# Attention and mixture of experts: maxima turned by VectorE, output copied by ScalarE and scaled by GpSimd

## What was changed

The values are placed, and the output scaled, by GpSimd instead of ScalarE and VectorE. VectorE turns the maxima itself in blocks of 32 x 32 and writes them to `shift`; four DMAs instead of one bring a group's to the query stack; the sign is taken by a term of -1.0 on the key side. The output is turned into a bank of `ps_t` at step 5 instead of a slot of `ps_s` at step 3; ScalarE copies `ps_out` after the fifth exponential (`k == 4`) instead of the sixth, and copies the turned output to `turned` after the twelfth; VectorE inverts the sums from there. In the last batch the routed rows are summed ahead of the attention output, and VectorE adds the last two groups itself.

```diff
-        pool.memset(k_terms[:, :, SHIFT_SLOT, :].bitcast(F32), 1.0).then_inc(terms_set, 1)
+        pool.memset(k_terms[:, :, SHIFT_SLOT, :].bitcast(F32), -1.0).then_inc(terms_set, 1)
...
-    MAX_STEP = 3
-    OUT_STEP = 3
+    OUT_STEP = 5
+    BLOCK = 32
...
-        maxima = sb("maxima", [P, 2, UNITS], F32)
-        shift = sb("shift", [UNITS, 2, P], F32R)
+        maxima = sb("maxima", [P, 2, BLOCK], F32R)
+        shift = sb("shift", [P, 2, BLOCK], F32R)
+        turned = sb("turned", [P, 2, T], F32)
...
             def load_shift(g, par, made):
-                sp.wait_ge(t_freed, made)
-                sp.dma_start(q_stack[SHIFT_SLOT:P:ROWS, g, :].bitcast(F32),
-                             shift[:, par, :].bitcast(F32)).then_inc(shift_loaded, 16)
+
+                sp.wait_ge(shift_made, made)
+                rows = q_stack[SHIFT_SLOT:P:ROWS, g, :].rearrange("j (n c q) -> j n c q", n=NB, q=BLOCK)
+                for c in range(P // BLOCK):
+                    sp.dma_start(rows[:, :, c, :].bitcast(F32),
+                                 shift[c * BLOCK:c * BLOCK + UNITS, par, :].bitcast(F32)).then_inc(shift_loaded, 16)
...
# GpSimd
+            def place_values(n, par):
+                pool.wait_ge(v_loaded, n * 16 + 16)
+                if not (fixed(n) and n < 2):
+
+                    pool.wait_ge(pv_done, n * (2 * UNITS) - 2 * UNITS)
+                pool.tensor_tensor(v_one[:, par, :, :, PAIR_ROWS:PAIR_ROWS + DH],
+                                   v_in[:, :, :].rearrange("p n (h d) -> p n h d", d=DH),
+                                   ones[:, 0:DH].rearrange("p (a b d) -> p a b d", a=1, b=1).broadcast_to(
+                                       [P, NB, HEADS, DH]), ALU.mult).then_inc(v_placed, 1)
+
+            def normalise(n, par, i):
+
+                pool.wait_ge(recip_ready, n * 2 + (i + 1))
+                values = turned[:, i, :].rearrange("p (c r) -> p c r", r=ROWS)[:, :, 0:2 * PAIR_ROWS].rearrange(
+                    "p c (i r) -> p c i r", r=PAIR_ROWS)[:, :, :, 0:DH]
+                rb = recip[:, i].rearrange("p c (i o) -> p c i o", o=1).broadcast_to([P, NB * GROUP, 2, DH])
+                pool.tensor_tensor(attn[:, par, i].rearrange("p n j i d -> p (n j) i d"), values, rb,
+                                   ALU.mult).then_inc(normalised, 1)
...
                 if not at_start(b):
                     take_picks(b - 1)
                     gather(b - 1)
-                    add_up(b - 1, 1 - par)
+                    normalise(b - 1, 1 - par, 1)
+                    add_routed(b - 1, 1 - par)
+                    add_attention(b - 1, 1 - par, (0, 1))
+                if has_next(b):
+                    place_values(b + 1, 1 - par)
                 if prepares(b):
                     split_q(pool, b + 2, par)
                     split_k(pool, b + 2, par)
+                if not has_next(b):
+                    take_picks(b)
+                    gather(b)
+                    add_routed(b, par)
+                normalise(b, par, 0)
...
# TensorE
-            def turn_maxima(unit, at, par, read):
-
-                pe.wait_ge(s_freed, read)
-                t_free(unit)
-                pe.transpose(ps_t[0:UNITS, at, 0:P], maxima[:, par, :], ident[:, :]).then_inc(t_filled, 1)
...
                 pe.wait_ge(oT_ready, pairs)
-                s_free(use)
-                turn_blocks(ps_s[:, at, 0, :], oT[:, :].rearrange("p (n q) -> p n q", q=P)).then_inc(s_filled, 1)
+                t_free(use)
+                turn_blocks(ps_t[:, at, :], oT[:, :].rearrange("p (n q) -> p n q", q=P)).then_inc(t_filled, 1)
...
-                        if s == MAX_STEP and not at_end(b, g):
-                            turn_maxima(*max_use(b, r, g), (g + 1) % 2, maxima_read(b, g))
                         if s == OUT_STEP and g % 2 == 0 and not at_start(b, g):
-                            turn_output(*s_use(b, "out", g), b * 2 + g // 2)
+                            turn_output(*out_use(b, g), b * 2 + g // 2)
...
# ScalarE
-            def make_shift(unit, at, par):
-                act.wait_ge(t_filled, unit + 1)
-                act.activation(shift[:, par, :], ps_t[0:UNITS, at, 0:P], ACT.Copy, scale=-1.0).then_inc(t_freed, 1)
...
+            def read_turned(use, at, n, i):
+                act.wait_ge(t_filled, use + 1)
+                if not (fixed(n) and n == 0):
+
+                    act.wait_ge(normalised, n * 2 + (i - 1))
+                act.activation(turned[:, i, :], ps_t[:, at, :], ACT.Copy).then_inc(t_freed, 1)
...
-                        if k == 2 * MAX_STEP + 1 and not at_end(b, g):
-                            make_shift(*max_use(b, r, g), (g + 1) % 2)
-                        if k == 5 and g == 2:
+                        if k == 4 and g == 2:
                             read_output(b, 0)
-                        if k == 5 and g == 0 and not at_start(b):
+                        if k == 4 and g == 0 and not at_start(b):
                             read_output(b - 1, 2)
-                        if (g, k) == PLACE_AT and has_next(b):
-                            place_values(b + 1, 1 - par)
+                        if k == 2 * OUT_STEP + 1 and g == 2:
+                            read_turned(*out_use(b, g), b, 0)
+                        if k == 2 * OUT_STEP + 1 and g == 0 and not at_start(b):
+                            read_turned(*out_use(b, g), b - 1, 1)
...
# VectorE
-            def finish_output(use, at, n, g, par):
...
+            def make_shift(b, g, par):
+
+                G = b * GROUPS + g
+                dve.wait_ge(s_freed, G * PAIRS + PAIRS)
+                if not (fixed(G) and G < 2):
+
+                    dve.wait_ge(shift_loaded, G * (16 * P // BLOCK) - 16 * P // BLOCK)
+                dve.transpose(shift[:, par, :].bitcast(F32), maxima[:, par, :].bitcast(F32)).then_inc(shift_made, 1)
+
+            def invert_sums(use, n, i):
+
+                dve.wait_ge(t_freed, use + 1)
+                sums = turned[:, i, :].rearrange("p (c r) -> p c r", r=ROWS)[:, :, DH:2 * PAIR_ROWS:PAIR_ROWS]
+                dve.reciprocal(recip[:, i], sums).then_inc(recip_ready, 1)
...
+                dve.wait_ge(last_made, 1)
+                dve.wait_ge(total_step, n * TOTAL + (TOP_K + 2))
+                for g in (2, 3):
+                    add_heads(dve, par, g).then_inc(last_added, 1)
...
                     for k in range(PAIRS):
                         if ahead(b, g):
-                            take_maxima(*s_use(b, "pair", g, k), g % 2, k)
-                        if 2 * k + LATE == 2 * OUT_STEP and g == 2:
-                            finish_output(*s_use(b, "out", g), b, 0, par)
-                        if 2 * k + LATE == 2 * OUT_STEP and g == 0 and not at_start(b):
-                            finish_output(*s_use(b, "out", g), b - 1, 2, 1 - par)
+                            take_maxima(*pair_use(b, g + 2, k), g % 2, k)
+                        if k == 0 and not at_end(b, g):
+                            make_shift(b, g + 1, (g + 1) % 2)
+                    if g == 2:
+                        invert_sums(out_use(b, g)[0], b, 0)
+                    if g == 0 and not at_start(b):
+                        invert_sums(out_use(b, g)[0], b - 1, 1)
```

More of the change, by code:

```diff
@@ L205, in attention_block @@
         env[k] for k in ("B", "T", "D", "NB", "DH", "HEADS", "GROUPS", "ROWS", "G_ALL"))
-    routed_dram, base_dram, ident, picks, slots, y_stored, TILES = (
-        env[k] for k in ("routed_dram", "base_dram", "ident", "picks", "slots", "y_stored", "TILES"))
+    routed_dram, base_dram, ident, picks, slots, y_stored, TILES, ones = (
+        env[k] for k in ("routed_dram", "base_dram", "ident", "picks", "slots", "y_stored", "TILES", "ones"))
     UNITS = GROUP * NB
@@ L232, in attention_block @@
         v_one = sb("v_one", [P, 2, NB, HEADS, 3 * PAIR_ROWS], F32)
-        maxima = sb("maxima", [P, 2, UNITS], F32)
-        shift = sb("shift", [UNITS, 2, P], F32R)
+        maxima = sb("maxima", [P, 2, BLOCK], F32R)
+        shift = sb("shift", [P, 2, BLOCK], F32R)
+        turned = sb("turned", [P, 2, T], F32)
         probs = sb("probs", [P, NB, GROUP, T], F32)
         oT = sb("oT", [P, T], F32)
-        recip = sb("recip", [P, NB * GROUP, 2], F32)
+        recip = sb("recip", [P, 2, NB * GROUP, 2], F32)
         fence = sb("fence", [P, 1], F32)
@@ L261, in attention_block @@
         recip_ready = sem("recip_ready")
+        maxima_cleared = sem("maxima_cleared")
+        shift_made = sem("shift_made")
+        normalised = sem("normalised")
+        last_made = sem("last_made")
+        last_added = sem("last_added")
         TOTAL = TOP_K + 3
@@ L266, in attention_block @@
         TURN = 6
-        PLACE_AT = (1, 13)
-        PER_T = GROUPS * (UNITS + 1)
+        PER_T = GROUPS * UNITS + 2
         LEAD_S = 2 * PAIRS
-        PER_S = GROUPS * PAIRS + 2
-        assert TURN * PER_T % BANKS == 0 and PER_S % SLOTS_S == 0 and (B - 4) % TURN == 0 and TURN % 2 == 0
```

(132 more changed lines are left out.)

## What the kernel has to compute

```python
xn = layernorm(x)
# attention: 16 heads of 8; the softmax runs over the keys m
attn = einsum('bnhd,bmhd->bnmh', q, k) / sqrt(8)
w = softmax(attn, axis=2)
y = einsum('bnmh,bmhd->bnhd', w, v)
# mixture
shared = sum(ffn(xf, sw1[i], sw2[i], sw3[i]) for i in range(2))
rw, sel = top_k(xf @ router_w.T + expert_bias, 2); rw = softmax(rw)
out = x + y + shared + sum over the 2 picks of rw * ffn_expert(xf)
```

## Baseline

| what | value |
| --- | --- |
| median of 3 runs | 1115.44 us |
| the profiled execution: own time / span of its trace | 1120.71 / 1118.8 us |
| busy, share of the span: TensorE, VectorE, ScalarE, GpSimd | 93%, 85%, 78%, 49% |
| busy in 560 to 1040 us (480 us): TensorE / VectorE / ScalarE / GpSimd | 469.6 / 467.1 / 430.7 / 254.0 us |
| granted TensorE clock in 560 to 720, 720 to 880, 880 to 1040 us | 1.00, 1.00, 0.99 |
| exponentials of ScalarE, 560 to 1040 us | 782, mean 601 ns, idle ahead of them 49.1 us |
| exponentials back to back, 1097.96 us on | 24 in 12.89 us |
| copy `oT<-ps_out` / `shift<-ps_t` / `v_one<-v_in` on ScalarE, mean | 605 / 249 / 671 ns |
| turn of the maxima on TensorE; of the output, 4 matmuls at 703.64 us | 277 ns; 0.65 us |

### Profiler output for the unedited kernel

How to read it: one execution, slowest core, us unless ns; L and a number is a source line. 1 busy time by engine, 2 the same in 40 slices (tenths; PEclk the granted TensorE clock), 3 DMA queues, 4 the chain that set the end, 5 groups by cost and what they waited for, 6 DMA issues and landing times.

```text
span 1118.8 us, 26361 instructions
## 1 busy us (share of the span) xinstructions
PE 1044.8 (93%) x8319; PEld 565.7 (51%) x8319; DVE 953.7 (85%) x1333; ACT 869.4 (78%) x1678; POOL 551.0 (49%) x579
## 2 busy tenths in 40 slices
PE   4499999997999999799999999999999999999997
PEld 2267777765778888533333333333333333333333
DVE  6868875655777878799999999999999999999992
ACT  4456666656767777459998989899898989898896
POOL 0467777606333333316644644654465366446532
PEclk9689999998999999869999999999999999999999
DMA  8124557465766666324544444354444445444320
GB/s 257 34 94 153 188 202 248 157 206 161 210 196 187 176 188 180 119 50 86 124 96 84 121 105 105 87 125 98 87 116 107 102 87 124 96 96 116 88 54 25
DMA packets 124434, 143.63 MB, mean 128 GB/s; under 512 B 12384, under 2 KB 78368, under 8 KB 124320
## 3 DMA queue, kind: packets, MB, share of 16 engines
q1 hardware_dynamic: 116128, 125.34, 42.8%
q0 software_dynamic: 8192, 16.79, 4.9%
HBM read 64.46 MB, written 43.55 MB: 97 GB/s over the span
## 4 chain that ended last, share of the span: by engine, by line
PE 43%; DVE 5%; issue 5%; ACT 3%; POOL 1%; DMA 1%; SPq 0%; ACTq 0%; POOLq 0%; DVEq 0%
PE ps_out L525 20%; PE ps_t L507 20%; DVE maxima L642 5%; PE ps_s L488 2%; ACT oT L606 1%; ACT probs L621 1%; PE ps_t L535 1%; PE ps_s L497 1%; POOL routed L425 1%; DMA v_in<-v_dram 0%; POOL total L448 0%; DMA routed<-routed_dram,slot_tile 0%; SPq L165 0%; ACTq L617 0%; POOL total L440 0%
## 5 line engine op out<-in xcount | busy, mean ns | idle before, releaser
L642 DVE TENSOR_REDUCE maxima<-ps_s 128x2 f32<-128x1024 f32 x512 | 588.2, 1219 | 14.6 <-PE ps_s L497 13.2
L621 ACT ACTIVATE probs<-ps_t 128x512 f32<-128x512 f32 x1024 | 539.2, 600 | 64.6 <-PE ps_t L507 54.0
L507 PE MATMUL ps_t<-q_stack,k_stack 32*128 32x512 f32 x1024 | 325.1, 500 | 1.2 <-ACT probs L621 0.7
L525 PE MATMUL ps_out<-probs,v_one 128*18 128x256 f32 x4096 | 323.7, 388 | 2.2 <-issue 2.2
L497 PE MATMUL ps_s<-k_stack,q_stack 32*128 32x512 f32 x1024 | 261.7, 508 | 7.1 <-DVE maxima L642 4.7
L507 PEld LDWEIGHTS ps_t<-q_stack,k_stack 32*128 32x128 f32 x1024 | 148.3, 183 | 230.7 <-issue 122.2
L1089 POOL DMA_INDIRECT slots_dram<-xn,slot_in x128 | 136.8, 1069 | 84.2 <-issue 40.9
L1580 POOL TENSOR_TENSOR t_w<-tile_w_raw,t_w 128x768 fp32r<-128x768 f32 x39 | 72.7, 1863 | 150.7 <-ACT t_w L1676 150.7
L425 POOL DMA_INDIRECT routed<-routed_dram,slot_tile x128 | 122.0, 953 | 36.5 <-issue 34.2
L525 PEld LDWEIGHTS ps_out<-probs,v_one 128*18 128x18 f32 x4096 | 69.2, 96 | 123.2 <-ACT probs L621 61.5
L497 PEld LDWEIGHTS ps_s<-k_stack,q_stack 32*128 32x128 f32 x1024 | 96.7, 186 | 15.4 <-DVE maxima L642 11.4
(11 more groups left out here) (170 smaller groups left out, 1502.5 us busy)
## 6 DMA issues: line engine op xcount, KB each, us to landing
k_stack<-k_terms SPq DMA_DIRECT2D x64, 256.0 KB, 3.7
q_stack<-q_terms SPq DMA_DIRECT2D x64, 256.0 KB, 4.4
tile_w_raw<-experts_dram SPq DMA_DIRECT2D x39, 384.0 KB, 3.3
tile_xt<-slots_dram SPq DMA_DIRECT2D x39, 256.0 KB, 3.8
routed_dram<-y_out SPq DMA_DIRECT2D x39, 256.0 KB, 3.3
xn<-x_dram SPq DMA_DIRECT2D x16, 256.0 KB, 5.3
scale_of<-scale_dram SPq DMA_DIRECT2D x16, 256.0 KB, 4.8
s_res<-x_dram SPq DMA_DIRECT2D x16, 256.0 KB, 3.1
```

What stands on the lines that cost most here:

```text
L507: pe.matmul(ps_t[:, at, :], k_stack[rows, g, m * P:(m + 1) * P], q_stack[rows, g, :], start=True, stop=True, tile_position=(j * ROWS, 0)). ...
L525: mm = pe.matmul(ps_out[j * ROWS:j * ROWS + 2 * PAIR_ROWS, cols], v_one[:, par, m, g * GROUP + j, c0:c0 + 2 * PAIR_ROWS], probs[:, m, j, c ...
L621: act.activation(probs[:, m, j, :], ps_t[:, at, :], ACT.Exp).then_inc(t_freed, 1)
L642: dve.tensor_reduce(maxima[:, par, j * NB + n:(j + 1) * NB + n + 1:NB], ps_s[:, at], AX_X, ALU.max).then_inc(s_freed, 1)
```

## Expected

The prediction took VectorE to bound the attention stage: 0.35 us less in some 31 pairs, 11 us, and 1 us at the end, 1115.4 - 11 - 1 = 1103.5 us. It predicted 1104 us, 1096 to 1114 in 8 cases of 10.

## Measured

New time over old: 0.9838, so faster.

The changed kernel takes 1099.45 us, the median of 4 runs (1097.68 to 1101.76), beside 1115.65 us before (4 runs, 1115.17 to 1119.97). The ratio is 0.9838, 95% interval 0.9818 to 0.9857: 1.6% faster, some 16 to 18 us. The profiled execution of the kernel before was one of its slower ones (1120.71 us), so the two profiles differ by more than the medians do.

A forecast was written before the change was run, and what follows sets the result against it.

The forecast's parts named there:

- The attention stage runs at VectorE's pace: Attention stage before the change: VectorE needs 19.2 us of the 19.6 us a pair of groups takes.
- the multiply that leaves VectorE: VectorE's queue in each pair: the change takes off the multiply, 0.42 us, and leaves the reciprocal, 0.36 us.
- VectorE's queue after the change: Per pair: 18.4 us of reductions, 0.36 reciprocal and 0.3 for two block transposes, 19.1 us.
- The wait left: VectorE's wait for TensorE, about 0.5 us a pair: earlier copy and turn remove most, leaving 19.25 us a pair.
- stays below VectorE: ScalarE in a pair after the change: 34 operations of 0.54 us, 18.3 us, less than VectorE needs.
- the end: End of the kernel: four sums of 1.68 us become two short ones on VectorE, 0.5 us, saving 1 us.
- The slower way: Four shift transfers, last landing half a microsecond late: TensorE stands at each of 63 groups, about 1135 us; slower 0.14.

## Afterwards

### Why the range held and the reason did not

The main cause of the 16 us: before the change the pair of head groups was held, at 19.52 us, by the chain in which TensorE and ScalarE hand work to each other, and not by VectorE. The change took the turns of the maxima and the placing of the values out of that chain and shortened its way through the output's copy; the pair is now 18.93 us. With the maxima's turn alone moved to VectorE, the kernel was 0.8% faster (1108.5 beside 1117.7 us) and the pair 19.21 us, though VectorE had more to do. With the output put back to its early place in the changed kernel, the pair was 19.14 us and the time 1105.3 us. With the placing of the values put back on ScalarE, the pairs that hold one took 19.2 us, the others 18.9, and the time was 1102.7 us. No run moves the output alone in the kernel before, so its share there is not shown.

**"The attention stage runs at VectorE's pace" was wrong for the kernel before**, and it is the step that failed. The prediction read it from 18.4 us of reductions in a pair of 19.6, and booked the multiply that leaves VectorE as the larger part of the gain. With the multiply simply left out of the kernel before, the ratio to it was 0.9992 (0.9977 to 1.0008): VectorE waited 0.66 us instead of 0.2 us at the same place. A queue that is busy 97% of a stretch was not what set its length. The trace of before did not tell it plainly. VectorE's waits in the pair ended with score tiles from TensorE, and from 600 to 980 us the chain that ended last has no piece of VectorE; but both hold in the changed kernel too, where VectorE does set the pace. The multiply left out or put back tells the two apart.

**The multiply did matter, for another reason.** With all of the change but the multiply, the kernel took 1114.2 us and 19.42 us a pair: once the other chain is shorter, VectorE sets the pace, and then its 0.46 to 0.49 us count in full. The parts are not a sum. In the kernel before the multiply is worth nothing and the maxima alone 9 us; in the changed kernel the multiply is worth about 14 us, the place of the output about 6 and the placing of the values 3 to 5, with intervals that overlap.

**That 1104 us came close to 1099.45 is luck in part.** The forecast was 19.25 us a pair, 0.35 us less in each of 31 pairs, 11 us; measured were 18.93 us, 0.59 us less in each of 20 pairs in the loop, 11.8 us, and little in ten others. Inside the pair two sizes were off in opposite directions. VectorE's queue after the change is 18.6 us, not 19.1: the prediction divided 17.23 us by 15 for 1.15 us a reduction, but the last one's full duration and small gaps were in that; starts behind each other are 1.13 us apart, 0.3 us less in 16. The reciprocal takes 0.26 us of the queue, not 0.36, and a block transpose 0.12, not 0.15. The wait left is 0.33 us, not 0.15.

**ScalarE "stays below VectorE"** held in the sum but not quite in time, as the 0.3 us that a placing on ScalarE costs shows.

**Start and end.** Nothing was forecast for the start; in the profiles 3.3 us came before the first output copy, 1.6 us of them before the first turned scores (482.70 instead of 484.26 us). That first part is not shown to be the change's: with only the multiply left out of the kernel before, and the maxima turned as before, these scores started at 481.89 us. It is the same with the clock, which TensorE was granted at 0.50 (1.2 GHz) from 470 to 490 us while it made the first score tiles and stood for VectorE between them: in 490 to 495 us it was granted 0.50 before, 0.87 after and 0.78 without the multiply. From the first turned scores to the first output copy took 25.2 us before, 24.9 without the multiply, 24.0 with the maxima's turn alone moved and 23.4 after, where the copy also comes one exponential sooner; so about 1 us is the maxima's. For the end 1 us was forecast and 1.4 us measured.

**The slower way**, four shift transfers landing too late, did not come about: no wait of TensorE for them shows in the changed kernel.

What stays open is the stop of TensorE near 1032 us, where the loop ends, with nothing in the profile that it waited for. Both kernels whose maxima are turned by TensorE have it: 2.25 us in the kernel before, and 1.6 us in that without the multiply, after which the granted clock was 0.55 and 0.50 for some 2 us. The pair around it took 23.35 and 22.27 us, 3 to 4 us more than its neighbours. In the six kernels with the maxima turned by VectorE no stop of this kind is longer than 0.3 us there. So some 3 to 4 us of the gain go with the maxima's turn in this way; what the stop is, no run shows. Also only argued, from the 0.28 us that one turn takes, is which half of the maxima's 0.31 us a pair is TensorE's turn and which ScalarE's copy.

### What to carry to other kernels

When the work of a queue is within 4% of the time of a step, it need not be the one that sets the pace; a run that leaves one instruction of it out tells it in one step, where neither the busy share nor the chain of waits could. Price the parts of such a change together: a part that is worth nothing alone can be what keeps the gain of another, and shifting work to the engine that looks full can pay if it shortens the chain the engine waits for. Take the price of an instruction in a full queue from the distance of starts, not from its duration or from the length of a row of them.

### What the runs showed of the hardware

A block transpose of 128x32 f32 on VectorE took 0.20 us and 0.12 us of its queue. It replaced a turn on TensorE (277 ns), a copy on ScalarE (249 ns) and their two handovers. The Trainium skill, page "VectorE: DVE Perf Modes", section "Rules for kernel authors", calls VectorE's transpose the fastest for 32x32 blocks; the trace agrees in so far as 0.20 us is below the 0.28 us of the turn on TensorE, and no run here tries a third way. Four small transfers in place of one, 0.53 us each in the issuing queue at the median, cost nothing that could be seen: the chain has no piece of theirs.

A multiply of 128x256 on GpSimd took 641 ns by its record, 424 ns on VectorE. The placing of the values took 1284 ns on GpSimd and 671 ns on ScalarE. Moving them to GpSimd paid all the same: in the changed kernel the multiply back on VectorE cost about 14 us and the placing back on ScalarE 3 to 5. GpSimd, 54% busy, has no piece of the chain from 600 to 980 us.
